# One block for each expert part with a per-tile output bias, a chunked last feed-forward, and a shared dBx product in the scan

**Profile.** One profiled execution on the slowest core, in us unless ns is written; L12 is line 12 of the kernel. 1 busy time (PEld: TensorE's weight loads), 2 busy tenths in 40 slices (PEclk: granted clock), 3 DMA queues, 4 the chain that ended last, 5 costly groups with the idle time before them and its releaser, 6 DMA issues. The chain is left out here.

```text
span 1526.0 us, 25137 instructions
## 1 busy us (share of the span) xinstructions
PE 1147.5 (75%) x8413; PEld 732.7 (48%) x8413; DVE 908.8 (60%) x2939; ACT 673.7 (44%) x1180; POOL 533.1 (35%) x670
## 2 busy tenths in 40 slices
PE   8876766775188656159955999959983999869997
PEld 3322222244178644159952677634332677734544
DVE  3599999974345453345548888833654777740100
ACT  2784545542023200022215888727654788622221
POOL 6288756632614310633335223010006655100000
PEclk9899999997579955579985999979995999979999
DMA  2993000003112203211120000020000000020000
GB/s 56 203 220 54 1 0 0 0 1 118 48 46 59 86 10 133 75 48 46 42 78 10 2 3 2 2 44 1 0 1 9 2 3 3 3 78 1 0 0 27
DMA packets 81748, 57.75 MB, mean 38 GB/s; under 512 B 15459, under 2 KB 70645, under 8 KB 81622
## 3 DMA queue, kind: packets, MB, share of 16 engines
q1 hardware_dynamic: 77078, 46.77, 13.5%
q0 software_dynamic: 4544, 9.38, 1.9%
HBM read 27.61 MB, written 28.52 MB: 37 GB/s over the span
## 5 line engine op out<-in xcount | busy, mean ns | idle before, releaser
L899 POOL TENSOR_TENSOR hC<-h,Cs 128x1024 f32<-128x1024 f32 x64 | 153.3, 2395 | 89.9 <-DVE h L815 86.9
L648 PE MATMUL bank<-hC,ident 128*128 128x512 f32 x256 | 133.7, 647 | 43.6 <-POOL hC L899 43.6
L815 DVE TENSOR_TENSOR_SCAN h<-bank,state,dBx 128x512 f32<-128x512 f32 x128 | 157.3, 1271 | 2.0
L1292 POOL DMA_INDIRECT moe_answers<-moe_yw,moe_xg x78 | 83.0, 1065 | 149.2 <-DVE moe_yw L1398 148.0
L2222 DVE CUSTOM_DVE_ANT_0 decay_below<-bank,decay_q_mask 128x256 bf16<-128x256 f32 x256 | 97.7, 420 | 20.5 <-PE bank L2035 19.7
L2222 DVE CUSTOM_DVE_ANT_0 window_below<-bank,window_q_mask 128x192 bf16<-128x192 f32 x256 | 80.5, 354 | 39.9 <-PE bank L2035 38.1
L732 ACT ACTIVATE bank<-dt,A 128x512 f32<-128x512 f32 x128 | 83.5, 684 | 40.8 <-DVE h L815 40.0
L648 PEld LDWEIGHTS bank<-hC,ident 128*128 128x128 f32 x256 | 46.2, 199 | 107.9 <-POOL hC L899 69.0
L1309 PE MATMUL bank<-moe_xgT,moe_wac 128*128 128x128 f32 x624 | 87.0, 285 | 6.2 <-issue 3.7
L2162 ACT ACTIVATE decay_pb<-bank 128x512 f32<-128x512 f32 x128 | 76.4, 599 | 33.9 <-PE bank L2050 33.2
L1324 PE MATMUL bank<-moe_wd,moe_hT 128*128 x624 | 83.2, 278 | 5.6 <-DVE moe_hT L1386 2.7
(11 more groups left out here) (459 smaller groups left out, 2887.3 us busy)
## 6 DMA issues: line engine op xcount, KB each, us to landing
moe_slots<-blank SPq DMA_DIRECT2D x16, 1040.0 KB, 15.6
moe_xg<-moe_slots SPq DMA_DIRECT2D x78, 65.0 KB, 1.8
moe_wa<-in_moe_w SPq DMA_DIRECT2D x2, 2048.0 KB
moe_back<-moe_answers SPq DMA_DIRECT2D x16, 256.0 KB, 5.0
moe_wu<-in_moe_wu SPq DMA_DIRECT2D x1, 2048.0 KB
deep_w<-in_deep_w SPq DMA_DIRECT2D x3, 512.0 KB, 5.3
moe_answers<-moe_yw,moe_xg POOLq DMA_INDIRECT x78
moe_slots<-blank SPq DMA_DIRECT2D x2, 520.0 KB, 12.8
```

The lines of the kernel that those rows point to most:

```text
L648: last = nc.tensor.matmul(sum_bank(hh)[:], k.ident[:], hC[:, u % 2, hh, :], start=(n == 0), stop=(n == NS - 1))
L815: v.tensor_tensor_scan(h[:, u % 2, hh, :], decay_bank(u, hh)[:], dBx[:, u % 2, hh, :], state[:, n, hh:hh + 1], ALU.mult, ALU.add).then_inc ...
L899: g.tensor_tensor(hC[:, u % 2], h[:, u % 2], Cs[:, u % 2, None, :].to_broadcast([P, H, CW]), ALU.mult).then_inc(q_hC, 1)
L1292: nc.gpsimd.indirect_dma_start(answers, bass.IndirectOffsetOnAxis(index, 0), yw[:, i % NY, :], None)\
```

**Timings so far.**

| what | value |
|---|---|
| time, median of 3 runs | 1526.35 us |
| the profiled execution: its own time, its span | 1527.76 us, 1526.0 us |
| busy, share of the span: TensorE, VectorE, ScalarE, GpSimd | 75%, 60%, 44%, 35% |
| mean granted clock of TensorE | 0.872 |
| stretch 80 to 380 us (most of the scan): busy TensorE, VectorE, ScalarE, GpSimd | 209.8, 261.8, 150.3, 181.6 us |
| stretch 380 to 460 us (end of routing, first expert tiles): the same | 39.8, 35.7, 10.8, 35.7 us |
| stretch 1400 to 1526 us (last feed-forward): the same | 116.7, 11.5, 25.9, 0.0 us |

**Task.**

```python
x = x + mamba(ln(x)); x = x + moe0(ln(x)); x = x + linear(ln(x)); x = x + moe1(ln(x))
x = x + decay(ln(x)); x = x + deep(ln(x)); x = x + window(ln(x)); x = x + ffn3(ln(x))

# mamba: 256 channels, 16 states each
def step(h, inp):
    dt_t, B_t, C_t, x_t = inp
    dA = jnp.exp(dt_t[..., None] * A)
    h = dA * h + dt_t[..., None] * B_t[:, None, :] * x_t[..., None]
    return h, jnp.sum(h * C_t[:, None, :], axis=-1)
y = (ys + D * xc) * silu(z)                    # then y @ out_proj_w, a layer norm and a small feed-forward

# moe0: 8 experts, the 2 best of each row, their weights normalised to a sum of 1
y_e = relu(xf @ w1[e] + b1[e]) @ w2[e] + b2[e]
out = sum over the two experts of combine[:, e] * y_e
# moe1: the same routing without biases, y_e = (silu(xf @ wg[e]) * (xf @ wu[e])) @ wd[e]

# ffn3
h = silu((x @ w1.T) * s1) * ((x @ w2.T) * s2)
h = gelu((h @ h1.T) * sh1);  h = gelu((h @ h2.T) * sh2);  out = (h @ w3.T) * s3
```

**Patch.** In the scan the columns 384 to 511 of dBx are made by GpSimd from step 24 on, out of a copy of B that ScalarE takes from the bank. D x becomes a product with a diagonal matrix that TensorE adds to the sum of the chunk, and VectorE's gating reads the banks. Each expert part is one block; the first one adds the expert's output bias to each tile on VectorE, and ScalarE weights the tile by its share. The answers are fetched by two queues. The last feed-forward is one block without a loop: the norm goes by chunks between the products, each weight has a semaphore of its own, the scale columns come already transposed, and the output is stored by pairs of tiles.

```diff
 # mamba
+    WD, FIRST_SHARED = 384, 24
+    shared = lambda u: max(0, u - FIRST_SHARED)
 # TensorE: y_sum(u)
+                if n == NS // 2:
+                    pe.wait_ge(q_diag, H)
+                    for hh in range(H):
+                        last = nc.tensor.matmul(sum_bank(hh)[:], diag[:, hh, :], xc[:, hh, cols(c)], start=False, stop=False)
 # ScalarE, step u, after the two decays
+                if u >= FIRST_SHARED:
+                    act.wait_ge(q_b, u + 1)
+                    wait(act, q_rest, shared(u - 1))
+                    nc.scalar.activation(Bs[:, u % 2, :], b_bank[:, WD:CW], ACT.Copy).then_inc(q_bs, 1)
 # VectorE
-            def skip(c):
-                dve.wait_ge(q_y, (c + 1) * NS)
-                for hh in range(H):
-                    v.scalar_tensor_tensor(out=yT[:, hh, :], in0=xc[:, hh, cols(c)], scalar=Dp[:, hh:hh + 1],
-                                           in1=sum_bank(hh)[:], op0=ALU.mult, op1=ALU.add).then_inc(q_yc, 1)
             def gated(c):
-                dve.wait_ge(q_yc, H * (c + 1))
-                v.tensor_tensor(yT[:], yT[:], sz[:, :, cols(c)], ALU.mult).then_inc(q_yg, 1)
+                dve.wait_ge(q_y, (c + 1) * NS)
+                for hh in range(H):
+                    v.tensor_tensor(yT[:, hh, :], sum_bank(hh)[:], sz[:, hh, cols(c)], ALU.mult).then_inc(q_yc, 1)
...
-                v.tensor_tensor(dBx[:, u % 2], dtx[:, :, cols(c)], b_bank[:, None, :].to_broadcast([P, H, CW]),
-                                ALU.mult).then_inc(q_dBx, 1)
+                wait(dve, q_bs, shared(u + 1))
+                w = WD if u >= FIRST_SHARED else CW
+                v.tensor_tensor(dBx[:, u % 2, :, 0:w], dtx[:, :, c * CW:c * CW + w],
+                                b_bank[:, None, 0:w].to_broadcast([P, H, w]), ALU.mult).then_inc(q_dBx, 1)
...
                 dve.wait_ge(q_dBx, u + 1)
+                wait(dve, q_rest, shared(u + 1))
 # GpSimd
+            def rest_of_dBx(u):
+                c = u // NS
+                pool.wait_ge(q_bs, shared(u + 1))
+                pool.wait_ge(d_dtx, H * c)
+                g.tensor_tensor(dBx[:, u % 2, :, WD:CW], dtx[:, :, c * CW + WD:(c + 1) * CW],
+                                Bs[:, u % 2, None, :].to_broadcast([P, H, CW - WD]), ALU.mult).then_inc(q_rest, 1)
...
+                if FIRST_SHARED <= u + 2 < U:
+                    rest_of_dBx(u + 2)
+                if u == 4:
+                    pool.wait_ge(w_out, 16 * 7)
+                    for hh in range(H):
+                        g.tensor_scalar(diag[:, hh, :], k.ident[:], Dp[:, hh:hh + 1], None, ALU.mult).then_inc(q_diag, 1)
 # experts: one block, with what the second held moved behind the first, engine by engine
-            gates += [(gb[:], t[pre + "_gate_b"].partition_broadcast(P)), (bd[:], t[pre + "_b2"])]
+            gates += [(gb[:], t[pre + "_gate_b"].partition_broadcast(P)), (bd[:], t[pre + "_b2"].partition_broadcast(P))]
 # SyncE
+                sp.wait_ge(s_table, 2)
+                for i in range(NT):
+                    if i % GROUP == 0:
+                        rows_of = values(ENGINE.SP, basei, i, slots.shape[0] - P)
+                    if i == 0:
+                        sp.wait_ge(s_sent, 16 * 2 * T)
...
+                fetch_answers(sp, 0)
 # ScalarE
+                def share_of(i):
+                    loaded(act, i)
+                    act.wait_ge(s_yb, i + 1)
+                    sent_out(act, i - NY)
+                    nc.scalar.activation(yw[:, i % NY, :], yb[:, i % 2, :], ACT.Copy, scale=xg[:, i % NB, P + 1:P + 2])\
+                        .then_inc(s_yw, 1)
...
+                if gated:
+                    nc.scalar.activation(warm[:], k.mhalf[:, 0:1], ACT.Silu)
+                for i in range(-2, NT + 2):
...
+                    if not gated and 0 <= i - 2:
+                        share_of(i - 2)
...
+                fetch_answers(act, 1)
 # TensorE and VectorE, first expert part: the chain comb, its transposes, the products with bd and the sums onto X go
-                    for c in range(C):
-                        dve.wait_ge(s_ct, c + 1)
-                        also(v.tensor_copy(combT[:, of(c), :],
-                                           bank[1 + c % 2][0:E, :].rearrange("p (i q) -> p i q", i=CT)))
-                        dve.wait_ge(s_bo, c + 1)
-                        xt = k.X[:, of(c), :]
-                        v.tensor_tensor(xt, bank[6 + c % 2][:].rearrange("p (i d) -> p i d", i=CT), xt, ALU.add)\
-                            .then_inc(s_bx, 1)
 # VectorE, weigh(i)
+                    if gated:
...
+                    else:
+                        wait(dve, s_yw, i - 1)
+                        bias = bd[:, bass.ds(experts_of[i], 1), :].rearrange("p o d -> p (o d)")
+                        v.tensor_tensor(yb[:, i % 2, :], bank[6 + i % 2][:, 0:P], bias, ALU.add).then_inc(s_yb, 1)
 # ffn3: one block; norm_tensor, norm_scalar and norm_rows of chunks 1 to 3 come ahead of the products 3, 4 and 6
+                sp.dma_start(w1[:], t["f3_w1"]).then_inc(l_w1, 16)
+                sp.dma_start(w2[:], t["f3_w2"]).then_inc(l_w2, 16)
...
+                for n in range(C * CT // 2):
+                    pair = slice(2 * n, 2 * n + 2)
+                    sp.wait_ge(s_x, n + 1)
+                    sp.dma_start(rows[:, pair], k.X[:, pair]).then_inc(k.stored, 16)
...
-                with pe.Fori(0, C // 2) as it:
+                for it in range(C // 2):
                     for b in range(2):
+                        if q == 0:
+                            k.norm_tensor(L0)
...
+                            if n in turns:
+                                k.norm_tensor(L0 + turns.index(n) + 1)
...
-                                last = nc.tensor.matmul(bank[b][:, i * P:(i + 1) * P],
+                                last = nc.tensor.matmul(bank[2 * b + i // 2][:, i % 2 * P:(i % 2 + 1) * P],
```

More of the change, by code:

```diff
@@ L272, in mamba @@
         blocks = lambda n: t[n].rearrange("(h p) -> p h", p=P)
-        names = ("b", "c", "dA", "cs", "dBx", "h", "hC", "st", "y", "yc", "yg")
-        q_b, q_c, q_dA, q_cs, q_dBx, q_h, q_hC, q_st, q_y, q_yc, q_yg = (k.sem("q_" + n) for n in names)
+        names = ("b", "c", "dA", "cs", "dBx", "h", "hC", "st", "y", "yc")
+        q_b, q_c, q_dA, q_cs, q_dBx, q_h, q_hC, q_st, q_y, q_yc = (k.sem("q_" + n) for n in names)
+        q_bs, q_rest, q_diag = k.sem("q_b_copied"), k.sem("q_dBx_rest"), k.sem("q_diag")
+        shared = lambda u: max(0, u - FIRST_SHARED)
         o_mm, o_x1 = k.sem("o_mm"), k.sem("o_x1")
@@ L984, in experts @@
         ba = None if gated else sb("ba", [P, E, FB])
[L985 to L988, removed]
+        bd = None if gated else sb("bd", [P, E, P])
+        yb = None if gated else sb("yb", [P, 2, P])
+        warm = sb("warm", [P, 1])
         lg, top = sb("lg", [P, T, E]), sb("top", [P, T, E])
@@ L1027, in experts, with loaded, sent_out, values @@
         if not gated:
-            gates += [(gb[:], t[pre + "_gate_b"].partition_broadcast(P)), (bd[:], t[pre + "_b2"])]
+            gates += [(gb[:], t[pre + "_gate_b"].partition_broadcast(P)), (bd[:], t[pre + "_b2"].partition_broadcast(P))]
         of = lambda c: slice(c * CT, (c + 1) * CT)
+        s_ld = [sem(f"load{b}") for b in range(NB)]
+        s_out = [sem(f"out{b}") for b in range(NY)]
+        s_tx, s_xT, s_wc, s_g, s_u, s_h1, s_hT, s_y, s_yw = (
+            sem(n) for n in ("tx", "xT", "w_copied", "g", "u", "h1", "hT", "y", "yw"))
+        s_yb = sem("y_plus_b")
+        y_read = s_yw if gated else s_yb
+        s_back, s_sum, s_x = [sem(f"back{c}") for c in range(C)], sem("sum"), sem("x")
+        hidden_done = s_u if gated else s_g
+        def loaded(engine, i):
+            engine.wait_ge(s_ld[i % NB], 16 * (i // NB + 1))
+        def sent_out(engine, i):
+            if i >= 0:
+                engine.wait_ge(s_out[i % NY], 16 * (i // NY + 1))
+        def values(engine, table, i, top_value):
+            reason = "counted up to the number of tiles, and the expert is held below their number"
+            return nc.values_load_multi_w_load_instructions(
+                table[0:1, i:min(i + GROUP, NT)], engines=[engine], min_val=0, max_val=top_value,
+                skip_runtime_bounds_check_because=reason)[1]
+        def fetch_answers(engine, j):
+            rows_of_all = answers[j * k.N:(j + 1) * k.N, :].rearrange("(p t) d -> p t d", t=T)
+            for c in range(C):
+                engine.dma_start(back[:, c, j], rows_of_all[:, of(c), :]).then_inc(s_back[c], 16)
         with nc.Block() as block:
@@ L1037, in _ @@
                     sp.dma_start(dst, src).then_inc(s_w, 16)
+                sp.wait_ge(s_table, 2)
[4 more added lines that the diff above has]
+                        sp.wait_ge(s_sent, 16 * 2 * T)
+                    sent_out(sp, i - NB)
+                    sp.dma_start(xg[:, i % NB, :], slots[bass.ds(rows_of[i % GROUP], P), :]).then_inc(s_ld[i % NB], 16)
```

(202 more changed lines are left out.)

162 lines of the change are left out of this document (33 added, 129 removed).

**Estimate beforehand.** Each stage waits for the one before, so gains add, with VectorE setting the scan's pace: scan 14 us, experts 12 and last feed-forward 8 sum to 34 us, giving 1492 us, range 1483 to 1503 us.

**Effect.** The edit saved 2.5% of the run time.

The changed kernel takes 1487.59 us, the median of four runs (1485.52 to 1490.66), against 1525.74 us for the kernel before in the same comparison: 38.1 us less, a ratio of 0.9745 with a 95% interval of 0.973 to 0.976. The forecast was 1492 us, in a range of 1483 to 1503.

A forecast was written before the change was run, and what follows sets the result against it.

The forecast's parts named there:

- the scan's term: Scan: shared dBx 11 us, plus D x and gating 5 us, with some friction: 14 us gained.
- VectorE sets the scan's pace, so what it gives away counts: Scan: a step costs VectorE 3.74 us; 40 steps from step 24 each get about 0.29 us shorter, 11 us.
- friction: Scan: an unitemised allowance that brings the gains of 11 and 5 us down to 14 us.
- The four extra products: Scan: TensorE was said to have room for four extra matmuls, with no cost counted.
- D x and gating: Scan's four chunks: skip passes go, gating becomes two PSUM passes of about 1.4 us; 1.3 us saved each, 5 us.
- GpSimd and VectorE run side by side without slowing each other: Scan: GpSimd's 3.1 us a step stays under VectorE's 3.45; opposite case, steps stretch to 4.7 us, near 1542 us (slower 0.04).
- The first tile waits for the bias chain and a block boundary, not for the scatter: First expert part: in one block without the chain, tiles start near 424 us instead of 435.4 us, 11.5 us gained.
- The output bias per tile lies beside the tiles: First expert part: the bias addition and the pass on ScalarE lie beside TensorE's tiles.
- longer drain: Expert parts: the longer drain after the change costs about 0.7 us.
- The second expert part loses only its boundary: Second expert part: only the block boundary goes, estimated at 1.5 us; both expert parts together 12 us.
- The last feed-forward gains 8 us: Last feed-forward: chunked normalisation gives about 4 us and stores by pairs another 4 us, 8 us.
- the chunked norm: Last feed-forward: TensorE idles 3.5 us before its first product; normalising by chunks gives about 4 us.

**Why the prediction came out right, and where it did not.**

The time was right: 1492 us forecast, 1487.6 us measured, inside the range. But the scan's term was too large, those of the experts and of the last feed-forward were too small, and one gain was not foreseen. By the two profiled executions the forecast has 3.5 us too much in the scan, and 3.2 us too little in the experts, 5.8 in the last feed-forward and 3.3 in a stretch that it left out; that the first partly offsets the others is luck.

The main cause of the result is that waits at the joins of stages went away: of the 42.2 us between the two profiled executions, 12.5 us are the wait ahead of the first expert tile, 2.8 us the same wait in the second expert part, and 13.8 us the start, the loop and the end of the last feed-forward. The scan gives 10.5 us, and there VectorE has less work. Changed alone, the scan, the experts and the last feed-forward saved 8.8, 18.4 and 15.3 us, 42.5 together; the whole change saved 38.1 us in one comparison and 44.9 us in another.

- **VectorE sets the scan's pace, so what it gives away counts.** Right as a mechanism, too large as a number: 14 us were forecast (11 for the shared products, 5 for D x, 2 off for friction) and 10.5 measured. The 40 shortened dBx products save 40 x 0.269 = 10.8 us, as forecast, and GpSimd's 2.36 + 0.73 = 3.1 us stayed below the step. The step itself was not 3.74 us, the sum of its three durations: from scan to scan it takes 3.60 us before and 3.34 us with sharing.

  The term that failed is the friction. With the sharing taken out again the scan took 244.7 us, and 238.4 us in the trace with sharing that agrees with it in VectorE's longest wait within the scan (3.26 us): 6.3 of the 10.8 us are left. 1.8 us go back in the first shared steps, where GpSimd does a layer norm of x for 3.14 us between its first two quarters. At two later chunk ends the gating waits 0.33 us for TensorE's sum, and the next addition 2.11 instead of 1.57 us for TensorE's product, another 1.7 us. About 1 us is spread over other steps. The four extra products that the forecast gave to TensorE are sixteen in the trace, 0.59 us each.

  D x and gating gave 4.4 us, where 5 were forecast for four chunks; the fourth chunk's gating lies behind the last scan, and from there to the next part's first statistics it is 42.7 us before and after. The forecast took VectorE's idle time, 1.0 us, from the rows of the scans and products alone. In the same view of the kernel before stands the addition at the chunks' ends, which waits for TensorE:

```profile
L790 DVE TENSOR_TENSOR xo<-bank,xo 128x512 f32<-128x512 f32 x3 | 2.1, 692 | 7.7 <-PE bank L659 7.7
```

- **GpSimd and VectorE run side by side without slowing each other.** The forecast took this for granted, and it held: the scan and dBx take one operand from a bank, and the scans cost 1271 ns before and 1270 ns after, while GpSimd's busy time in the 60 us from 200 on rose from 37.47 to 50.56 us. The Trainium skill, "SBUF — State Buffer", section "Who interferes with whom", says that a VectorE instruction with at most one input in SBUF, outside the two-port modes, does not contend with GpSimd. The trace agrees.

The rows of the view by stretches (stretch, its length, then the busy time of TensorE, its weight loads, VectorE, ScalarE and GpSimd, the clock and the DMA) are this one of the kernel before:

```profile
200.00:260.00 60.00, 42.53 (x108) 14.59 (x108) 56.57 (x50) 31.04 (x62) 37.47 (x16) 0.97 0.00 0
```

and this one of the changed kernel:

```profile
200.00:260.00 60.00, 43.86 (x120) 17.15 (x121) 56.88 (x54) 37.41 (x83) 50.56 (x35) 1.00 0.00 1
```

- **The first tile waits for the bias chain and a block boundary, not for the scatter.** Right, and well sized: 11.5 us forecast, 12.5 measured. With the chain left out and both blocks kept, the wait from the last scatter to the first tile fell from 16.8 to 7.2 us, and in one block it is 4.3. The output bias per tile lies beside the tiles, as forecast: from the first tile to the last addition it takes 101.8 to 103.6 us in the five traces with it and 102.3 to 103.2 us in the four without. The 0.7 us allowed for a longer drain is within that spread, so it is neither shown nor refuted.
- **The second expert part loses only its boundary.** Right as a mechanism, sized at about half: 1.5 us were estimated, from no row of the trace, and 2.8 measured.
- **The last feed-forward gains 8 us.** This is the step that failed most in size: 13.8 us, of which the store's 3.6 were forecast (4). The forecast took the idle time in front of the first product, 3.5 us, as the measure of the chunked norm and made it 4. But the first product did not only lose that idle time: it no longer waits for the statistics, the transposes and the copies of the other 12 tiles. It starts 10.0 us earlier, and from there to the second layer, with the transposes of three chunks (0.60 us each) moved in between, it takes only 1.5 us more. With the whole norm put in front again, all else kept, the part took 171.8 instead of 165.0 us, and the second layer started 29.3 instead of 22.5 to 23.0 us after the part's first statistics. The merged block and the new loads give about 2.2 us, and the loop's boundary and the shorter last additions the remaining 1.7 (13.8 - 8.5 - 3.6).
- **Not foreseen:** 3.3 us in the unchanged stretch from the second expert part to the end of the decay mixer. They come with the bias chain's code, and not with anything the change was meant to do: with the chain alone left out of the kernel before, the stretch became 3.4 us shorter. It takes 220.7 to 221.5 us in three traces of kernels that have the chain, and 218.1 to 219.0 us in six that have not, wherever the rest of the change is in or out.

**What to carry to other kernels.**

The idle time in front of an operation is a poor measure of what an earlier start brings: ask what the operation needs at least, find where that is ready, and subtract only the work that moves behind it. For a join of two stages, look for the last thing that the first work behind it needs, here the scatter, and count everything else between the two as movable. When an idle engine gets a share of a saturated one's work, read its timeline at the first shared step, since work that it already had there is paid for by the engine that was to be relieved.

**What the hardware showed that was not expected.**

At the end of the decay mixer the program branches on a flag that VectorE has just made. From there to the next part's first instruction VectorE waited 5.72, 6.30 and 6.12 us in the three kernels that have the bias chain, and 2.80 to 2.86 us in the six traces without it, although neither the branch nor what surrounds it differs. Removing the chain removes instructions of TensorE and VectorE some 580 us ahead of the branch. The traces tell one thing more. In each of the three long waits a 16 KB packet of the DMA queue that the trace calls "instruction" starts 2.4 us after the flag, takes 0.92 to 1.59 us, and the wait ends 2.3 to 2.4 us after the packet has. In the six short waits no such packet starts until 0.2 to 0.4 us before their end. The packets of the stretch from 1012.9 to 1018.2 us of the kernel before, and of that from 987.3 to 989.6 us of the changed kernel:

```profile
q8 instruction: 1, 0.02, 1.1%
...
DMA packets 0, 0.00 MB, mean 0 GB/s; under 512 B 0, under 2 KB 0, under 8 KB 0
```

So, by the queue's name, code was being loaded within the long waits and not within the short ones. That the place of the code in memory decides this would fit, but no run moved the code alone, and it stays open.
